# Vision tower with windowed attention: q and k computed turned, and laid out by DMA through DRAM

## The diff under test

q and k are computed turned (the weights are the stationary operand, three tiles of 128 output rows), split into parts on two staging tiles, and written to a DRAM scratch. From there six DMAs for each group of heads (8 and 4) place the parts into one tile a head. The mask rows now lie at rows 64 to 93 of each head's tile, for q and for k, and are loaded once. The row offsets (minus the maxima) are turned in a small tile of their own and copied by one DMA a group into row 48 of q. TensorE's transposes of the stacks and the evictions behind them are gone. The norm runs three images ahead instead of two, and the order of the steps is new: score products of image n and maxima products of image n + 1 alternate head by head. GpSimd's step order changes with the norm; `values`, `project` and the MLP stages change only in what they wait for or prepare.

```diff
 EPS = 1e-5
 WS = 16.0
 SS = WS * WS
-STACK = 64
-MASK0 = 3 * HD
-MAXROW = STACK - 1
+STACK = 3 * HD
+MAXROW = STACK
+MASK0 = 64
+FIRST = 8
 BAR = 2.0 ** 15
...
-    q_stack = [sb(f"q_stack{i}", [P, 2, HEADS, STACK], F16) for i in range(2)]
-    k_stack = [sb(f"k_stack{i}", [P, 2, HEADS, STACK], F16) for i in range(2)]
-    qT = sb("qT", [P, HEADS // 2, NP], F16)
-    qT2 = [sb(f"qT2_{i}", [P, HEADS // 2, NP], F16) for i in range(2)]
-    kT = [[sb(f"kT{i}_{r}", [P, HEADS // 2, NP], F16) for r in range(2)] for i in range(2)]
+    stage_hi = [sb(f"stage_hi{i}", [P, 3, NP], F16) for i in range(2)]
+    stage_lo = [sb(f"stage_lo{i}", [P, 3, NP], F16) for i in range(2)]
+    qT = [sb(f"qT{i}", [P, HEADS, NP], F16) for i in range(2)]
+    kT = [sb(f"kT{i}", [P, HEADS, NP], F16) for i in range(2)]
+    offset = [sb(f"offset{i}", [P, 2 * HEADS], F16) for i in range(2)]
+    offset_row = [sb(f"offset_row{g}", [2 * n, P], F16) for g, n in enumerate((FIRST, HEADS - FIRST))]
+    saved = nc.dram_tensor("qk_saved", (2, 2, 3 * P, NP), F16, kind="Internal").ap()
...
-        consts += [(kT[b][r][:, :, :], a["key_rows"][:, r, :].unsqueeze(1).broadcast_to([P, HEADS // 2, NP]))
-                   for b in range(2) for r in range(2)]
-        consts += [(query_rows[:, :, :, :], a["query_rows"])]
+        consts += [(t[b][:, :, :], a[rows].unsqueeze(1).broadcast_to([P, HEADS, NP]))
+                   for t, rows in ((kT, "key_rows"), (qT, "query_rows")) for b in range(2)]
...
+        def save(l, m, b):
+
+            sp.wait_ge(qk_hi, count(l, 2, m, 2))
+            sp.wait_ge(qk_lo, count(l, 2, m, 2))
+            need(sp, qk_in[0], count(l, 6 * 16, m, -6 * 16))
+            need(sp, qk_in[1], count(l, 6 * 16, m, -6 * 16))
+            sp.dma_start(saved[b, 0].rearrange("(c p) n -> p c n", p=P), stage_hi[b][:, :, :]).then_inc(qk_saved, 16)
+            sp.dma_start(saved[b, 1].rearrange("(c p) n -> p c n", p=P), stage_lo[b][:, :, :]).then_inc(qk_saved, 16)
+
+        def spread(l, m, b, g):
+
+            need(sp, prob_mm, count(l, HEADS, m, (FIRST, HEADS)[g] - 2 * HEADS))
+            sp.wait_ge(qk_saved, count(l, 2 * 16, m, 2 * 16))
+            heads = (slice(0, FIRST), slice(FIRST, HEADS))[g]
+            for t, first, parts in ((qT, 0, (0, 1, 0)), (kT, D, (0, 0, 1))):
+                for at, x in enumerate(parts):
+                    rows = saved[b, x, first + heads.start * HD:first + heads.stop * HD, :]
+                    sp.dma_start(t[b][at * HD:(at + 1) * HD, heads, :],
+                                 rows.rearrange("(h d) n -> d h n", d=HD)).then_inc(qk_in[g], 16)
+
+        def row_of_maxima(l, m, b, g):
+
+            sp.wait_ge(max_out, count(l, 2, m, g + 1))
+            heads = (slice(0, FIRST), slice(FIRST, HEADS))[g]
+            sp.dma_start(qT[b][MAXROW:MAXROW + 1, heads, :].rearrange("a h (t q) -> a (h t) q", q=P),
+                         offset_row[g][:, :]).then_inc(max_in[g], 16)
+
+        for l in range(DEPTH + 1):
+            def step(n, b):
+                if within(n + 1):
+                    spread(l, n + 1, 1 - b, 1)
+                if within(n):
+                    row_of_maxima(l, n, b, 1)
+                if within(n + 2):
+                    save(l, n + 2, b)
+                    spread(l, n + 2, b, 0)
+                if within(n + 1):
+                    row_of_maxima(l, n + 1, 1 - b, 0)
+
+            save(l, 0, 0)
+            spread(l, 0, 0, 0)
+            attention_steps(sp, -1, step)
...
-            def qk_high(m, b, t):
-                act.wait_ge(qk_mm, count(l, 2, m, t + 1))
-                src = work[1 - t][:, 0:2 * D].rearrange("p (s h d) -> p s h d", s=2, d=HD)
-                q_out = q_stack[b][:, t, :, 0:2 * HD].rearrange("p h (r d) -> p h r d", r=2)
-                k_out = k_stack[b][:, t, :, 0:4 * HD].rearrange("p h (r d) -> p h r d", r=4)[:, :, 0:3:2, :]
-                q_in = src[:, 0, :, :].unsqueeze(2).broadcast_to([P, HEADS, 2, HD])
-                k_in = src[:, 1, :, :].unsqueeze(2).broadcast_to([P, HEADS, 2, HD])
-                act.activation(q_out, q_in, ACT.Copy).then_inc(qk_hi, 1)
-                act.activation(k_out, k_in, ACT.Copy).then_inc(qk_hi, 1)
+            def qk_high(m, b, i):
+                act.wait_ge(qk_mm, count(l, 2, m, i + 1))
+                need(act, qk_saved, count(l, 2 * 16, m, -2 * 16))
+                if i == 0:
+                    act.activation(stage_hi[b][:, 2, :], work[1][:, 0:NP], ACT.Copy).then_inc(qk_hi, 1)
+                else:
+                    act.activation(stage_hi[b][:, 0:2, :], work[0][:, :].rearrange("p (c n) -> p c n", c=2),
+                                   ACT.Copy).then_inc(qk_hi, 1)
...
-            def qk_low(m, b, t):
-                src = work[1 - t][:, 0:2 * D].rearrange("p (s h d) -> p s h d", s=2, d=HD)
-                dve.wait_ge(qk_hi, count(l, 4, m, 2 * t + 2))
-                dve.tensor_tensor(q_stack[b][:, t, :, 2 * HD:3 * HD], src[:, 0, :, :],
-                                  q_stack[b][:, t, :, 0:HD], ALU.subtract).then_inc(qk_lo, 1)
-                dve.tensor_tensor(k_stack[b][:, t, :, HD:2 * HD], src[:, 1, :, :],
-                                  k_stack[b][:, t, :, 0:HD], ALU.subtract).then_inc(qk_lo, 1)
+            def qk_low(m, b, i):
+                dve.wait_ge(qk_hi, count(l, 2, m, i + 1))
+                if i == 0:
+                    dve.tensor_tensor(stage_lo[b][:, 2, :], work[1][:, 0:NP], stage_hi[b][:, 2, :],
+                                      ALU.subtract).then_inc(qk_lo, 1)
+                else:
+                    dve.tensor_tensor(stage_lo[b][:, 0:2, :], work[0][:, :].rearrange("p (c n) -> p c n", c=2),
+                                      stage_hi[b][:, 0:2, :], ALU.subtract).then_inc(qk_lo, 1)
...
-            def set_max(m, b):
-                dve.wait_ge(max_done, count(l, HEADS, m, HEADS))
-                row = q_stack[b][:, :, :, MAXROW]
-                dve.scalar_tensor_tensor(row, row_max[b][:, :, :], -1 / SS, row, ALU.mult, ALU.add).then_inc(max_set, 1)
+            def set_max(m, b, g):
+                lo, hi = ((0, FIRST), (FIRST, HEADS))[g]
+                dve.wait_ge(max_done, count(l, HEADS, m, hi))
+                place = offset[b][:, 2 * lo:2 * hi].rearrange("p (h t) -> p h t", t=2)
+                dve.scalar_tensor_tensor(place, row_max[b][:, :, lo:hi].rearrange("p t h -> p h t"), -1 / SS, place,
+                                         ALU.mult, ALU.add).then_inc(max_set, 1)
+
+            def max_row(m, b, g):
+                dve.wait_ge(max_turned, count(l, 2, m, g + 1))
+                need(dve, max_in[g], count(l, 16, m, 0))
+                n = 2 * (FIRST, HEADS - FIRST)[g]
+                dve.tensor_copy(offset_row[g][:, :], work[1].bitcast(F16)[0:n, 0:P]).then_inc(max_out, 1)
...
+            def turned_product(dst, b, tile):
+
+                for c in range(2):
+                    for x, w, rows in parts(C + c):
+                        last = pe.matmul(dst, lhsT=qkv_w[l][0:rows, c, w, tile * P:(tile + 1) * P], rhs=xT[b][0:rows, c, x, :],
+                                         start=(c == 0 and x == 0 and w == 0), stop=(c == 1 and x == 1))
+                return last
+
+            def qk(m, b, i):
+                if i == 0:
                     pe.wait_ge(xT_ready, count(s_norm, 1, m, 1))
-                    need(pe, v_lo, count(l, 1, m, 0))
                     if isinstance(m, int) and m == 0:
                         if l:
                             pe.wait_ge(hid_ready, count(l - 1, 3, IMAGES - 2, 3))
                         else:
                             pe.wait_ge(h_ready, IMAGES)
+                    elif isinstance(m, int) and m == 1:
+                        pe.wait_ge(qk_lo, count(l, 2, 0, 1))
+                    else:
+                        need(pe, max_out, count(l, 2, m, -2))
+                    turned_product(work[1][:, 0:NP], b, 2).then_inc(qk_mm, 1)
                 else:
-                    need(pe, h_ready, count(stage, 1, m, -2 if not isinstance(m, int) or m >= 2 else -1))
-                affine(work[1 - t][:, 0:2 * D], xT[b], t, qkv_w[l], 0, 2 * D).then_inc(qk_mm, 1)
+                    need(pe, h_ready, count(stage, 1, m, -3) if not isinstance(m, int) or m >= 4 else
+                         count(stage, 1, 0, -1))
+                    need(pe, qk_lo, count(l, 2, m, 0))
+                    turned_product(work[0][:, 0:NP], b, 0)
+                    turned_product(work[0][:, NP:2 * NP], b, 1).then_inc(qk_mm, 1)
...
-            def turn_stack(stack, w, half, done):
-                flat = stack[:, :, :, :].rearrange("p t h s -> p t (h s)")
-                for j in range(3):
-                    for t in range(2):
-                        last = pe.transpose(
-                            work[w].bitcast(F16)[:, j * NP + t * P:j * NP + (t + 1) * P],
-                            flat[:, t, (3 * half + j) * P:(3 * half + j + 1) * P], ident16[:, :])
```

(186 more changed lines are left out.)

176 lines of the change are left out of this document (49 added, 127 removed).

## The computation

```python
q = qkv[:, :, 0].transpose(0, 2, 1, 3)
k = qkv[:, :, 1].transpose(0, 2, 1, 3)
v = qkv[:, :, 2].transpose(0, 2, 1, 3)
attn = jnp.einsum('bhnd,bhmd->bhnm', q, k) * (scale * temp[l])
attn = jnp.where(mask[None, None], attn, -1000000000.0)
attn = jax.nn.softmax(attn, axis=-1)
o = jnp.einsum('bhnm,bhmd->bhnd', attn, v).transpose(0, 2, 1, 3).reshape(B, N, Dd)
h = h + o @ proj_w[l].T + proj_b[l]
```

## Baseline

| | |
|---|---|
| time, median of 3 runs | 1577.8 us (1577.06 to 1583.0) |
| the profiled execution | 1583.7 us, span 1581.9 us |
| TensorE matmul, weight load | 80%, 66% busy |
| VectorE | 70% |
| ScalarE | 56% |
| GpSimd | 57% |
| DMA | 25.33 MB, 16 GB/s over the span |

### Profiler output for the unedited kernel

One profiled execution on the slowest core, in us unless ns is written; L12 is line 12 of the kernel. 1 busy time (PEld: TensorE's weight loads), 2 busy tenths in 40 slices (PEclk: granted clock), 3 DMA queues, 4 the chain that ended last, 5 costly groups with the idle time before them and its releaser, 6 DMA issues. The chain is left out here.

```text
span 1581.9 us, 45349 instructions
## 1 busy us (share of the span) xinstructions
PE 1260.3 (80%) x16989; PEld 1039.6 (66%) x16989; DVE 1115.1 (70%) x2623; ACT 879.6 (56%) x1835; POOL 906.9 (57%) x1092
## 2 busy tenths in 40 slices
PE   4777888888889998888888889988888888622651
PEld 3565777677778876776767778867777777511240
DVE  4545777888747766888888567757777777455886
ACT  2434767777732226777777612247777777411862
POOL 4342666666666744666666757626666666665020
PEclk9886988999989998999999899999999999755876
DMA  6430000000000000000000000000000000000002
GB/s 216 149 124 1 3 0 0 0 0 0 2 2 0 0 0 1 2 0 0 0 0 1 2 0 0 0 1 2 0 0 0 0 0 2 22 30 1 0 1 76
DMA packets 12868, 25.33 MB, mean 16 GB/s; under 512 B 1611, under 2 KB 9549, under 8 KB 12788
## 3 DMA queue, kind: packets, MB, share of 16 engines
q1 hardware_dynamic: 12788, 24.24, 4.8%
HBM read 21.23 MB, written 3.01 MB: 15 GB/s over the span
## 5 line engine op out<-in xcount | busy, mean ns | idle before, releaser
L457 POOL TENSOR_TENSOR prob_parts<-probs,prob_parts 128x352 f16<-128x352 f32 x384 | 322.9, 855 | 142.9 <-ACT prob_parts L592 142.8
L589 ACT ACTIVATE probs<-prob_scores 128x352 f32<-128x352 f32 (+1 forms) x576 | 277.9, 482 | 147.7 <-PE prob_scores L1148 144.4
L1172 PE MATMUL attended<-v,prob_parts 128*128 128x17 f16 x6336 | 233.6, 171 | 7.0 <-POOL prob_parts L457 3.1
L827 DVE TENSOR_REDUCE row_max<-max_scores 128x2 f32<-128x352 f32 x384 | 185.3, 518 | 64.1 <-PE max_scores L1121 63.7
L1172 PEld LDWEIGHTS attended<-v,prob_parts 128*128 128x128 f16 x6336 | 214.7, 96 | 20.5 <-POOL prob_parts L457 10.1
L460 POOL TENSOR_TENSOR prob_parts<-probs,prob_parts 128x384 f16<-128x384 f32 x192 | 174.2, 921 | 83.7 <-ACT prob_parts L595 83.7
L1148 PE MATMUL prob_scores<-qT,kT 128*128 128x176 f16 (+2 forms) x1152 | 186.2, 245 | 9.4 <-ACT prob_parts L592 6.8
L1121 PE MATMUL max_scores<-kT,qT 128*128 128x176 f16 (+2 forms) x1152 | 179.9, 246 | 6.4 <-DVE row_max L827 3.7
L592 ACT ACTIVATE prob_parts<-prob_scores 128x352 f16<-128x352 f32 x384 | 183.3, 477 | 0.0
L1044 PE MATMUL work<-qkv_w,xT 96*128 96x192 f16 (+3 forms) x1152 | 175.7, 298 | 8.5 <-ACT qT L572 2.9
L1092 PE MATMUL work<-ident,q_stack 128*128 128x128 f16 x1152 | 95.8, 231 | 92.0 <-DVE q_stack L836 52.3
(11 more groups left out here) (223 smaller groups left out, 2703.0 us busy)
## 6 DMA issues: line engine op xcount, KB each, us to landing
pixels<-in_pixels SPq DMA_DIRECT2D x8, 768.0 KB, 4.8
hid<-in_pixels SPq DMA_DIRECT2D x8, 768.0 KB, 5.8
raw<-in_fc_w SPq DMA_DIRECT2D x4, 576.0 KB
kT<-in_key_rows SPq DMA_DIRECT2D x4, 384.0 KB
out<-yT SPq DMA_DIRECT2D x16, 96.0 KB
out<-yT SPq DMA_DIRECT2D x16, 87.8 KB
raw<-in_qkv_w SPq DMA_DIRECT2D x2, 432.0 KB
raw<-in_patch_w SPq DMA_DIRECT2D x1, 576.0 KB
```

The costliest lines, as they stand in the source:

```text
L457: pool.tensor_tensor(local_view(lo), probs[hd % PB][:, 0:2 * WIDE].rearrange("p (a c) -> p a c", a=2), local_view(hi), ALU.subtract).then_ ...
L589: act.activation(probs[hd % PB][:, 0:width], scores[:, 0:width], ACT.Exp, scale=1 / SS).then_inc(exp_done, 1)
L827: dve.tensor_reduce(row_max[b][:, :, hd], scores[:, 0:2 * WIDE].rearrange("p (t k) -> p t k", t=2), AX.X, ALU.max).then_inc(max_done, 1)
L1172: last = pe.matmul(out[:, t, hd, :], lhsT=pr[:, x, col:col + P], rhs=v[b][:, w, kt, hd, :], start=first_part, stop=True, skip_group_check= ...
```

## Forecast, written ahead of the run

No engine was taken to fill a step; the chain from maxima to next scores filled the rest. Shorter attention steps gain 171 us, transfers and constants cost 40: 1577.8 - 171 + 40 = 1447 us, range 1375 to 1535.

## Measured

New time over old: 1.004, so close to no change.

| | time, median | ratio to before | 95% interval |
|---|---|---|---|
| before | 1576.8 us | 1 | |
| after | 1582.9 us | 1.004 | 1.0024 to 1.0057 |

1447 us was forecast, 1375 to 1535 as the range, and a time within 0.5% of before had a chance of 0.04. The kernel did not get faster at all (it is 0.4% slower, clear of the noise), although TensorE's transposes of q and k and the evictions behind them are gone. The profiled execution of after took 1581.7 us, with a span of 1579.8 us.

A forecast was written before the change was run, and what follows sets the result against it.

The forecast's parts named there:

- with some 2.5 us of waits left I take 15.2 us for a local step and 16.5 for a causal one: Attention stages: steps fall from 18.8 us local and 20.0 causal to 15.2 and 16.5, gaining 171 us.
- the 3.0 charged for 36 of them: TensorE, each attention step: 24 turns of q cost 2.0 us busy, 12 turns of k 1.0 us.
- 36 transposes an image: TensorE in attention: 24 turns of q (2.0 us busy, 1.9 idle a step) and 12 of k (1.0) go.
- ScalarE at about 10 us a step: Local attention step: ScalarE, busy 14.0 us, loses two evictions of 0.80 us and two alike, leaving about 10.
- VectorE at 12.7 us a step: Local attention step: VectorE, busy 15.3 us, loses as many shorter evictions as ScalarE, leaving about 12.7 us.
- late landings: Attention transfers through one DMA queue: 20 us charged in all for transfers that land late.
- filling the chain at stage starts: Three attention stage starts: 12 us charged for filling the chain of save, spread and row of maxima.
- constants: Constant loads, doubling from four loads of 384 KB: 8 us charged.
- the strongest rival: Attention transfers: spread waits for an earlier score product, maxima row queues behind; 5 us late every step, 1600 us; slower 0.12.
- 131 were forecast: Whole kernel: 171 us gained in the attention steps, less 40 us of charges, from 1577.8 to 1447 us.

## Afterwards

### Why the prediction was wrong

**The main cause of the outcome.** The change took work off TensorE, ScalarE and VectorE, but its new order of steps put VectorE's normalisation and cast (2.5 us) and a maximum between the turn of the attention output and the copy that the projection needs. TensorE then stood up to 2.2 us in 45 of the 48 steps, 90 us in all, and its clock fell behind that wait: a third of the time of the second local stage went by at 1.2 GHz (granted clock 0.83, against 0.99 before), and in the first local stage it was 0.82 against 0.92 (180 to 460 us). With that copy moved ahead of the normalisation the kernel took 1528.9 us instead of 1582.9, 0.971 of the kernel before, so the removed work was worth something, and this wait and its clock had taken it back. With one cast of 0.9 us moved from VectorE to ScalarE instead, it took 1523.4 us, and with both 1483.3 us. How much of the cast's gain the kernel before would have had too was not run. Nor was the normalisation put back to the step's start, where the kernel before has it.

**The step that failed: "with some 2.5 us of waits left I take 15.2 us for a local step and 16.5 for a causal one".** The 15.2 us are 12.7 us of work on TensorE and 2.5 us of waits. A local step took 19.1 us: TensorE was busy for 15.6 us of it (196.5 of 240 us) and idle for 3.5. Three things make up the 3.9 us.

- *The wait, about 1 us.* The waits were taken as a leftover of the old order. But the diff gave VectorE and TensorE a new order, and the order made a new wait. In one local step VectorE's maximum, normalisation, cast, maximum and copy end 4.0 us after the turn of the attention output (254.9 to 258.9 us), while TensorE is through with its own work in between after 1.9 us (256.8 us). Walking VectorE's list would have shown the wait but not its whole size: with the normalisation at the 0.67 us that it took before, and not 1.58, an estimate from these rows is 2.19 - 0.91 = 1.3 us.
- *The clock, about 1.4 us, absent from the sum.* Both stretches that the forecast started from had a granted clock of 1.00. With 16 matmuls of no use put in front of the projection, so that TensorE was busy while it waited, the kernel took 1541.2 us, 42 us less than without them; the granted clock of the second local stage was 0.98 and a local step 17.7 us. The projection began as late as before. This is the price of the clock by itself.
- *TensorE's own work, about 1.3 us.* In that run TensorE was busy, without the added matmuls, for about 14.0 us of a local step (178.05 of 200 us, times 17.7, less 1.8), where it had been 16.1 before. So the transposes gave back 2 us, and not the 3.0 charged for 36 of them. The charge was the busy time of their groups, and the groups overlap: between 680 and 840 us of the kernel before, the nine groups of TensorE's matmuls add up to 180 us, and the engine was busy for 137.

In the causal stage the step was 19.5 us against 16.5, with a granted clock of 0.93.

On the clock, the Trainium skill (TensorE: Matmul & The Clock Gate, "What's actually happening") says that the throttled state is the default and that activity releases it. The trace agrees: matmuls take their longer times after the wait (1.92 us for a projection) and the short ones in the run whose wait was filled with matmuls (1.17 us).

**What was removed.** The forecast took 36 transposes an image off TensorE with their waits, and evictions off ScalarE and VectorE. They are gone: ScalarE fell from 76% to 56% busy in the second local stage and VectorE from 82% to 73%. The forecast put ScalarE at about 10 us a step, where its own numbers give 10.8 (14.0 less four evictions of 0.80), and 10.6 were measured. ScalarE's part shows up as idle time ahead of the exponentials, 345 us after against 148 before.

**VectorE at 12.7 us a step.** It was 14.0 us (175.4 of 240 us, times 19.1). The two instructions of the normalisation went from a mean of 374 to 826 ns in the second local stage; they now lie beside GpSimd's run of four splits (the subtractions that give the low float16 parts of the probabilities). In the kernel before they fell into a gap of GpSimd (0.67 us for both), and the cast behind them, beside a split, took 0.93 us there too. With no transfers at all the two still took 829 ns each, so DRAM traffic is not the reason. The maxima, which read PSUM, took 518 ns before and 519 after. The Trainium skill (GPSIMD Engine Reference, "Specifications") states that GpSimd shares its SBUF interfaces with VectorE and that they contend when VectorE has two SBUF inputs or runs in a two-port mode. The trace agrees by which instructions slow down: normalisation and cast from SBUF do, maxima from PSUM don't. It does not show which of the two conditions holds for them. That GpSimd is what slows them rests on the timelines; no run took GpSimd's splits away.

**The transfers.** 20 us were charged for late landings, 12 us for filling the chain at stage starts and 8 us for constants, and the strongest rival let them land 5 us late in each step and had 1600 us. They landed in 2.0 to 2.2 us, and without them the kernel took 1562.0 us: 21 us less, with steady steps of 19.3 and 19.5 us as with them. So the rival was wrong, and that the time came out near its 1600 us is chance. The doubled constants were left in that run and weren't priced by themselves.

**What stays of the forecast.** With the copy first and the cast on ScalarE, steps of 16.8 and 17.2 us stand against the forecast 15.2 and 16.5, and the kernel took 96 us less than the kernel before, where 131 were forecast. In that run's local step TensorE was idle for 2.5 us, as forecast, and busy for 14.3 (170.3 of 200 us, times 16.8), so the whole 1.6 us lie in its busy time: the overlapping groups, and a clock still at 0.93. What is left of its waits is in part for the row offsets, which took VectorE 0.65 us on average there and 0.24 in the changed kernel. Moving the first score product ahead of two groups of transposes, to feed ScalarE and GpSimd earlier, changed nothing (1530.4 against 1528.9 us).

### What to carry to other kernels

When a diff takes work away and also changes the order, price the order first: for each instruction of the engine that is to be freed, list what the engine that it waits for has to do between the input being ready and the release. Here a wait on TensorE cost twice, once as time and once as clock, so price such a wait by a stretch at the lower level too; if the wait can't be removed, matmuls of no use in it may pay. Don't subtract a group's busy time from an engine's busy time where the groups add up to more than the engine. And try VectorE's SBUF-to-SBUF work where GpSimd rests, or on an engine that has time: here moving one cast to ScalarE was worth 60 us by itself.

### What was not expected of the hardware

- A wait of 2.2 us a step went with a fall of the granted clock from 0.99 to 0.83 in the second local stage, and filling it brought the clock to 0.98. In the causal stage the same wait cost less clock (0.93), and with 1.3 us it stayed at 1.00 there, but at 0.85 in the second local stage. Why the stages differ is open.
- Small VectorE instructions suffer too: with the copy first, the offset row of 16 columns took 0.82 us beside one of GpSimd's splits; in a causal step of the changed kernel it took 0.18 us just after one had ended.
- A 192 KB write to DRAM lands in 2.0 us and a 64 KB read in rows of 512 B in 2.2 us; 50 GB/s of such traffic did not show in the steady steps.
